# Eight transpositions of a tile in one group instead of two groups of four

**Profile.** One profiled execution on the slowest core, in us unless ns is written; L12 is line 12 of the kernel. 1 busy time (PEld: TensorE's weight loads), 2 busy tenths in 40 slices (PEclk: granted clock), 3 DMA queues, 4 the chain that ended last, 5 costly groups with the idle time before them and its releaser, 6 DMA issues. The chain is left out here.

```text
span 1013.8 us, 18517 instructions
## 1 busy us (share of the span) xinstructions
PE 958.4 (95%) x4490; PEld 788.4 (78%) x4490; DVE 863.2 (85%) x1702; ACT 692.1 (68%) x1266; POOL 498.8 (49%) x547
## 2 busy tenths in 40 slices
PE   4899999999998899999999999999999999999993
PEld 3678888888886678888788788778878878878873
DVE  5498889888886977799899979979979988997986
ACT  6767766676652578777777777777677777777751
POOL 1233322332231467566656566656565665656661
PEclk9999999999999999999999999999999999999997
DMA  9999998989853244433363334233332434333421
GB/s 334 321 343 325 343 275 265 281 268 277 265 178 125 82 144 166 177 141 134 109 224 103 137 109 145 98 123 130 127 111 100 143 109 140 99 127 121 139 69 51
DMA packets 54039, 176.33 MB, mean 174 GB/s; under 512 B 6354, under 2 KB 20466, under 8 KB 45170
## 3 DMA queue, kind: packets, MB, share of 16 engines
q1 hardware_dynamic: 54002, 175.94, 51.7%
HBM read 159.12 MB, written 16.79 MB: 174 GB/s over the span
## 5 line engine op out<-in xcount | busy, mean ns | idle before, releaser
L513 POOL TENSOR_TENSOR acc<-acc,em 128x512 f32<-128x512 f32 x184 | 272.2, 1479 | 180.7 <-DVE w L940 82.4
L1084 PE MATMUL bank<-X,af 128*128 128x512 f32 x1024 | 261.0, 404 | 5.1 <-DVE X L728 4.4
L886 DVE TENSOR_TENSOR elo<-em,ehi 128x512 fp32r<-128x512 f32 x256 | 259.2, 1012 | 0.0
L877 DVE SCALAR_TENSOR_TENSOR em<-bank,qsr,af 128x512 f32<-128x512 f32 x256 | 190.6, 745 | 67.4 <-ACT bank L639 64.3
L1084 PEld LDWEIGHTS bank<-X,af 128*128 128x128 f32 x1024 | 187.9, 191 | 43.1 <-issue 5.1
L639 ACT ACTIVATE bank<-slB,nsr 128x512 f32 (+1 forms) x256 | 175.1, 684 | 56.2 <-DVE em L877 54.1
L635 ACT ACTIVATE af<-adjw 128x512 fp32r (+1 forms) x256 | 161.0, 629 | 73.3 <-PE bank L1171 63.2
L1170 PE MATMUL bank<-af,xs 128*128 128x512 f32 x512 | 203.7, 398 | 3.6 <-ACT af L635 2.3
L1181 PE MATMUL bank<-ehi,xs 128*128 128x512 f32 x512 | 203.9, 398 | 3.3 <-ACT ehi L648 2.5
L1182 PE MATMUL bank<-ehi,xs 128*128 128x512 f32 x512 | 202.5, 396 | 0.0
L1171 PE MATMUL bank<-af,xs 128*128 128x512 f32 x512 | 201.8, 394 | 0.0
(11 more groups left out here) (97 smaller groups left out, 1044.3 us busy)
## 6 DMA issues: line engine op xcount, KB each, us to landing
raw<-in_adj_dram SPq DMA_DIRECT2D x128, 512.0 KB, 5.0
xs<-x_parts SPq DMA_DIRECT2D x64, 1024.0 KB, 4.8
x_parts<-x1p SPq DMA_DIRECT2D x32, 256.0 KB, 5.7
xe<-x_parts SPq DMA_DIRECT2D x32, 256.0 KB, 3.5
X_in<-in_x_dram SPq DMA_DIRECT2D x8, 512.0 KB, 8.7
xres<-in_x_dram SPq DMA_DIRECT2D x32, 128.0 KB, 4.0
adj_spill<-adjw SPq DMA_DIRECT2D x2, 2048.0 KB, 8.3
adjw<-adj_spill SPq DMA_DIRECT2D x2, 2048.0 KB, 10.6
```

Source lines behind the costliest of these rows:

```text
L513: pool.tensor_tensor(acc[:, :], acc[:, :], em[:, k % EM_SLOTS, :], ALU.add).then_inc(s_rs, 1)
L877: dve.scalar_tensor_tensor(out=em[:, k % EM_SLOTS, :], in0=e1x[:, :], scalar=qsr[:, col:col + 1], in1=af[:, k % AF_SLOTS, :].bitcast(F32), ...
L886: dve.tensor_tensor(elo[:, (k - 1) % EH_SLOTS, :], em[:, (k - 1) % EM_SLOTS, :], ehi[:, (k - 1) % EH_SLOTS, :].bitcast(F32), ALU.subtract) ...
L1084: ins = pe.matmul(bank[i][:, :], af0[:, unit, j * P:(j + 1) * P], X[:, unit * JU + j, :], start=(unit == 0 and j == 0), stop=(unit == UNIT ...
```

**Timings so far.**

| | us |
|---|---|
| median of 3 runs | 1014.35 (1014.28 to 1019.2) |
| the profiled execution | 1015.56 |
| its span in the profile | 1013.8 |
| TensorE matmul busy | 958.4 (95%) |
| VectorE busy | 863.2 (85%) |
| ScalarE busy | 692.1 (68%) |
| GpSimd busy | 498.8 (49%) |

**Task.**

```python
# layer 0; n = 4096, adj is n x n with zeros and ones
deg = jnp.maximum((adj != 0).astype(jnp.float32).sum(-1), 1.0)[..., None]
dinv = jax.lax.rsqrt(deg)
a_norm = dinv * (adj + jnp.eye(n)) * dinv
pooled = a_norm @ x + x
x = _layernorm(x + jax.nn.relu(pooled @ W0 + b0))
# layer 1: attention over adj, and adj @ (x @ W_gcnb), gated and summed
x = _layernorm(x + _L1_gnn_ref(x, adj, adj, ...))
```

**Modification.** In the function that orders TensorE's work on a tile, both halves of a tile's words are transposed first, and then the four units of sums of the tile before follow without transpositions between them. The pooled rows are still turned behind unit 0, the product still stands last. The function runs for 28 tiles in a loop, and for the first and the last turn outside it; the tiles 1 to 3 are written out elsewhere and keep their order.

```diff
             def tile(m, i):
 
-                for h in range(2):
-                    if there(m):
+                if there(m):
+                    for h in range(2):
                         turn(m, i, h)
-                    for unit in (2 * h, 2 * h + 1):
-                        if there(m - 1):
-                            sum_unit(m - 1, (i - 1) % 2, unit)
-                        if unit == 0 and there(m - 2):
-                            turn_pooled(m - 2, i)
+                for unit in range(UNITS):
+                    if there(m - 1):
+                        sum_unit(m - 1, (i - 1) % 2, unit)
+                    if unit == 0 and there(m - 2):
+                        turn_pooled(m - 2, i)
                 if there(m - 2):
                     product(m - 2)
```

**Predicted.** The prediction took TensorE to set the pace where the change acts, in the first layer. It summed 1014.35 + 2.8 for the transpositions - 0.3 for earlier words to 1016.8 us, 8 times in 10 between 1013.4 and 1018.6 us.

**After the run.** The kernel needs nearly the same time, 0.24% less.

The changed kernel is slightly faster, not slower as forecast. Over 20 runs each its median is 1013.51 us against 1015.23 us for the kernel before; the medians are 1.7 us apart, and the ratio over all runs is 0.9976, 95% interval 0.9965 to 0.9988, which is 1.2 to 3.6 us less. The profiled execution took 1013.8 us (1015.56 before), with a span of 1012.0 us (1013.8 before).

The account below looks back on a forecast made before the run.

Parts of the forecast that it names:

- 2.8 us more for the transpositions: First layer's loop: eight transpositions together take 0.82 us against 0.72 us, 0.10 us more for each of 28 tiles.
- 0.3 us elsewhere: End of the first layer: the last words come sooner, which might save some tenths of a microsecond; 0.3 us taken off.
- TensorE alone sets the pace of the first layer: First layer, 9.14 us a tile: VectorE and ScalarE wait for TensorE, so its cost changes enter the end time 28 times.
- a transposition among transpositions costs a fixed time: Groups of transpositions on TensorE: each further one costs 0.115 us, just what its weight load takes.
- eight together hold more than two fours: Transpositions of a tile's words on TensorE: 0.36 + 4 x 0.115 = 0.82 us together, against 2 x 0.36 = 0.72 us.
- The step that failed: Transpositions between long matmuls on TensorE: long neighbours cover weight loads, hiding about 0.10 us once for each group.
- the earlier words at the end of the layer: Border of the layers: the second half's words are ready some 4.4 us sooner; 0.3 us taken off the sum.
- The rival in the forecast: TensorE's loop tiles: a short group costs a change of pace; one fewer saves 0.1 us each, 1011.0 us; no own chance.

**Why the prediction was wrong.**

The forecast was 1016.8 us, 2.8 us more for the transpositions less 0.3 us elsewhere, with gains of over 0.5% at 3%. The kernel became 0.24% faster (ratio 0.9976, interval 0.9965 to 0.9988), so the sign was wrong, and the time lies at the low end of the range, which began at 1013.4 us (median 1013.51 us where the kernel before had 1015.23 us).

**The main cause.** Two groups of short matmuls between the long ones became one, and behind each such group the sums run slower for a while. With the second four transpositions left out altogether a tile took 8.69 us. As a group of their own between the sums they cost 0.47 us, together with the first four 0.42 us, which is no more than 4 x 0.109 us, their spacing within a group. The mean tile fell from 9.161 to 9.106 us, 0.055 us less, 1.5 us over 27 tiles: 0.10 to 0.14 us less for the last 24 sums of a tile, 0.08 us more for the transpositions. Some 0.08 us on both sides is only where the profile books the last transposition of a group; what is left is the pace of the sums. Another 0.37 us came from the first tile in the loop, where the second group now stands ahead of a wait of TensorE for VectorE. The spans of the two traces differ by 1.8 us.

**What was right.** That TensorE alone sets the pace of the first layer: it is busy for 246.00 of 246.00 us there, at full granted clock. That a transposition among transpositions costs a fixed time: forecast 0.115 us, measured 0.109 us. (That it is the time of the weight load is not shown: the recorded loads last 0.14 us each and overlap.) That eight together hold more than two fours from recorded start to recorded start: forecast 0.82 against 0.72 us, measured 0.80 against 0.72 us.

**The step that failed** is that a group of transpositions gets about 0.10 us hidden under its long neighbours, once for each group. The experiments show no such cover. The 0.36 us of a group of four were read from its start to the recorded start of the first sum, and that start is recorded 0.03 us after the last transposition's although the sum then takes 0.32 us to the next one instead of 0.23 us. So 0.08 us of the group are booked to the sums, once for each group. I took this as cover that merging would lose; it was only moved to another row. With the second four set directly ahead of another transposition, the same group held 0.44 us. So a tile did not grow by 0.10 us (2.8 us in all) but fell by 0.055 us.

**Two smaller terms** were off as well. The forecast took off 0.3 us for the earlier words at the end of the layer; the second layer's first matmul came only 1.63 us earlier where the end of the loop came 1.84 us earlier, so they brought nothing. These words are ready some 3.9 us sooner, not 4.4 us, as four transpositions of 0.11 us each still stand ahead of them. And the 0.37 us of the first tile in the loop were not in the sum at all.

**What was missing** is the slower pace of the sums behind short matmuls. It was in the trace of before: 16 sums behind a group of four take 3.73 to 3.76 us there, where 16 at the undisturbed 0.227 us take 3.63 us; 0.08 us of the difference is the transposition booked to them, the rest is a slower pace. Two numbers of before would have given the sign: a run of 8 sums takes 1.93 us, a run of 16 takes 3.745 us in the mean, so, if the slow part lies within the first eight sums, each run has a fixed price of 2 x 1.93 - 3.745 = 0.12 us, the 0.08 us booked to it included. Merging the last two runs saves it once, and the rows of the transpositions grow by 0.80 - 0.72 = 0.08 us: an estimate of 0.04 us less for each tile, the right sign and nearly the right size.

**The rival in the forecast** was this one: a short group costs a change of pace between transpositions and sums, and one change fewer saves 0.1 us in each tile, 1011.0 us in all. Measured it is 0.055 us. That the eight stand together is not what matters: with the second four beside the pooled rows' two a tile took 9.12 us, and with all eight there 9.11 us, against 9.11 us for the change and 9.16 us before. The kernel with all eight there has only one group of short matmuls between the products, and I expected 9.05 us of it; the eight sums behind the product, whose last two matmuls have 256 columns, were as slow as those behind transpositions (0.231 us each), so it returned to sums as often. Nor does the number of groups alone count: with the second four spread singly among the sums a tile took 9.18 us, 0.02 us more than before, as the sums between the groups were slow already.

**What stays open** is why TensorE runs the sums at 0.230 to 0.233 us in the mean instead of 0.227 us for about two microseconds behind short matmuls. The granted clock is full there and no engine is waited for, and it happens behind a single transposition without any semaphore as well. No run here tells the mechanism.

**What to carry to other kernels.**

When TensorE has no gaps, price a group by what the whole period loses without it, or by start-to-start times that include the neighbours on both sides. In these traces the start of a long matmul right behind a transposition is recorded early, by some 0.08 us. Put short matmuls into as few groups as the buffers allow, next to other short ones if possible, and ahead of a wait where there is one. But expect little, here 0.05 us for each group saved.

**What the runs showed of the hardware that was not expected.**

Sums of 128x512 with a weight load each keep 0.227 us at full granted clock, but 0.230 to 0.233 us in the mean over the first eight to eleven behind transpositions, and 0.231 us behind matmuls of 256 columns. The first matmul of 512 columns behind a transposition has its start recorded 0.03 us after it and the second's 0.31 to 0.32 us later.
